# Layer-1 attention of a two-layer transformer block: a head pair's later projection chunks placed inside the pair, and the output bias added in layer 0's feed-forward

**Profile.** How to read it: one execution, slowest core, us unless ns; L and a number is a source line. 1 busy time by engine, 2 the same in 40 slices (tenths; PEclk the granted TensorE clock), 3 DMA queues, 4 the chain that set the end, 5 groups by cost and what they waited for, 6 DMA issues and landing times. The chain is left out here.

```text
span 1833.8 us, 32845 instructions; the slowest of 8 cores (1819.1 to 1833.8 us)
## 1 busy us (share of the span) xinstructions
PE 1695.2 (92%) x10940; PEld 780.7 (43%) x10940; DVE 1174.0 (64%) x2109; ACT 882.5 (48%) x1948; POOL 113.7 (6%) x211
## 2 busy tenths in 40 slices
PE   5889899888999999999999999887889999999999
PEld 2333333333444444444454444433434443444444
DVE  3667767683552654534678888888857888773432
ACT  2556565652111001111226888787857878762321
POOL 1000000000000000000000111100620000000000
PEclk9999999998999999999999999997999999999999
DMA  9401112227883569760006888985124222332341
GB/s 228 96 13 59 59 59 70 73 55 159 243 228 82 186 202 239 232 154 1 1 1 85 115 105 116 127 119 91 36 97 157 70 80 77 108 127 97 110 138 46
DMA packets 191410, 198.95 MB, mean 108 GB/s; under 512 B 125200, under 2 KB 165264, under 8 KB 182672
## 3 DMA queue, kind: packets, MB, share of 16 engines
q1 hardware_dynamic: 176384, 164.22, 32.9%
q0 software_dynamic: 14864, 32.64, 11.8%
HBM read 166.53 MB, written 33.55 MB: 109 GB/s over the span
## 5 line engine op out<-in xcount | busy, mean ns | idle before, releaser
L830 PE MATMUL banks<-lnT,wgu 128*128 128x512 bf16 x1536 | 336.6, 382 | 1.6 <-PEq L278 1.6
L1732 PE MATMUL banks<-q1T,t 128*128 128x512 bf16 x1088 | 225.3, 366 | 12.9 <-DVE g1a L1868 12.4
L830 PEld LDWEIGHTS banks<-lnT,wgu 128*128 128x128 bf16 x1536 | 151.2, 99 | 185.7 <-issue 7.7
L892 ACT ACTIVATE f0si<-banks 128x1024 bf16<-128x1024 f32 x48 | 49.2, 1024 | 362.2 <-PE banks L830 362.2
L1758 PE MATMUL banks<-g1t,q1T 128*128 128x512 fp8e4 x896 | 193.6, 379 | 0.0
L936 DVE TENSOR_TENSOR f0hT<-f0si,banks 128x1024 bf16<-128x1024 bf16 x48 | 58.6, 1222 | 180.6 <-PE banks L830 180.3
L1732 PEld LDWEIGHTS banks<-q1T,t 128*128 128x128 fp8e4 x1088 | 98.5, 98 | 139.2 <-issue 32.5
L1260 PE MATMUL banks<-lnT,wqk 128*128 128x512 bf16 x496 | 133.9, 384 | 1.9 <-ACT a1qT L1398 0.9
L1758 PEld LDWEIGHTS banks<-g1t,q1T 128*128 128x128 bf16 x896 | 87.7, 98 | 105.7
L1411 ACT ACTIVATE a1pp<-banks,a1nm 128x192 bf16<-128x192 f32 x248 | 103.1, 427 | 46.1 <-DVE a1nm L1502 29.7
L517 ACT ACTIVATE a0bq<-banks,a0qb 128x1024 bf16<-128x1024 f32 (+3 forms) x128 | 96.9, 790 | 52.8 <-PE banks L421 52.4
(11 more groups left out here) (237 smaller groups left out, 2849.2 us busy)
## 6 DMA issues: line engine op xcount, KB each, us to landing
f0wst<-g1w_d SPq DMA_DIRECT2D x48, 1024.0 KB, 6.0
a0wst<-g1w_d SPq DMA_DIRECT2D x32, 512.0 KB, 3.6
q1T<-hs_scr SPq DMA_DIRECT2D x7, 2048.0 KB, 9.1
hs_scr<-g1hsp SPq DMA_DIRECT2D x26, 512.0 KB, 3.2
wgu<-f0wgu_d POOLq DMA_DIRECT2D x24, 512.0 KB, 6.6
xs<-x SPq DMA_DIRECT2D x8, 1024.0 KB, 12.1
t_scr<-f0wt SPq DMA_DIRECT2D x32, 256.0 KB, 3.4
xo<-xs SPq DMA_DIRECT2D x16, 512.0 KB, 8.9
```

What stands on the lines that cost most here:

```text
L830: mm = t.matmul(R[:, k % 4, 512 * n2:512 * (n2 + 1)], wgu[:, cc % 3, x, j, :], lnT[:, j, t0 + 512 * n2:t0 + 512 * (n2 + 1)], start=(j == 0 ...
L1732: mm = t.matmul(hc[:, n % 2, a:b], t1[:, (c + 16) % NC, j, :], q1T[:, j, a:b], start=(j == 0), stop=(j == ND - 1))
```

**Old kernel.**

| | before |
|---|---|
| time, median of 3 runs | 1833.04 us (1832.99 to 1833.12) |
| the profiled execution's own time | 1835.47 us |
| span of its slowest core | 1833.8 us |
| spans of the 8 cores | 1819.1 to 1833.8 us |
| PE, DVE, ACT busy in the span | 92%, 64%, 48% |
| mean granted TensorE clock of the slowest core | 0.973 |
| the 16 bias adds | from 941.1 us to 967.3 us |
| exponentials of block 0's row | pair 0 from 968.8 us, the last of pair 7 at 1254.8 us |

**Reference program.**

```python
x = x + _L0_attn_ref(_layernorm(x), ...)
x = x + _L0_ffn_ref(_layernorm(x), ...)        # (silu(x Wg^T) * (x Wu^T)) Wd^T
x = x + _L1_attn_ref(_layernorm(x), ...)
x = x + _L1_ffn_ref(_layernorm(x), ...)

def _L1_attn_ref(x, Wq, bq, Wk, bk, Wv, bv, Wo, bo, global_indices):
    q, k, v = proj(Wq, bq), proj(Wk, bk), proj(Wv, bv)
    ...
    out_rows = softmax(gq @ k^T * scale) @ v          # the global blocks' own rows
    out_local = softmax(qb @ kw^T * scale) @ vw       # kw, vw: blocks n-1, n, n+1
    out_gk = softmax(qb @ gk^T * scale) @ gv          # gk, gv: the global blocks
    final = out_local + out_gk
    final = final.at[:, :, global_indices].set(out_rows)
    ...
    return ctx @ Wo.T + bo
```

**Patch.** Ahead of pair 0 only q0, k0, v0, k3, v7, v1 and v2 are made (the first three still in the block before). The function `pieces` lists what is laid between the items of pair p: its own k1, q1, k2, q2 and q3 (with v3 to v6 in pairs 0, 2, 4 and 6, and v0, v7, v1, v2 of the next two pairs in pairs 1, 3 and 5), and then q0, k0 and k3 of pair p+1. That makes 12 chunks in each of pairs 0 to 6 and 5 in pair 7. Block 0's row comes after the tiles in pairs 0 to 6, and after tile 7 in pair 7; its transposes and its product with v follow in the next pair. Scores and products wait for the chunks that they read. The bias of tiles 0 to 13 is added in the down projection of layer 0's feed-forward, behind the norm of the tiles that `F0_BIAS` names; tiles 14 and 15 get it at the start of the attention. Weight loads, and the buffers of the row, are placed to suit.

```diff
+F0_BIAS = {5: (0, 1, 2), 6: (3, 4), 7: (5, 6), 8: (7,), 9: (8,), 10: (9,), 11: (10,), 12: (11,), 13: (12,), 15: (13,)}
...
                         norm_dve_apply(v, N, xs, lsc, it[1], it[1])
+                        for ti in F0_BIAS.get(it[1], ()):
+                            if ti == 0:
+                                v.wait_ge(l_c, 64)
+                            v.tensor_tensor(xs[:, ti, :], xs[:, ti, :], bo[:, :], ALU.add)
...
+A1_TILES = [tuple(range(18))] * 7 + [tuple(range(8)) + (16, 17) + tuple(range(8, 16))]
...
-    for c in range(4):
-        out += [("P", "q", 0, c, 0, ND), ("B", 4 * c), ("P", "k", 0, c, 0, ND), ("B", 4 * c + 1),
-                ("P", "v", 0, 2 * c, 0, ND), ("B", 4 * c + 2), ("P", "v", 0, 2 * c + 1, 0, ND), ("B", 4 * c + 3)]
-    items = [(p, m) for p in range(8) for m in (16, 17) + tuple(range(NT))]
+    out += [("P",) + x + (0, ND) for x in (("q", 0, 0), ("k", 0, 0), ("v", 0, 0), ("k", 0, 3), ("v", 0, 7),
+                                           ("v", 0, 1), ("v", 0, 2))]
+    out[3:3] = [("B", 14)]
+    out[5:5] = [("B", 15)]
+    items = [(p, m) for p in range(8) for m in A1_TILES[p]]
     fill, n = [], 0
+
+    def pieces(p):
+        own = [("k", p, 1), ("q", p, 1), ("k", p, 2), ("q", p, 2)]
+        if p % 2 == 0 and p < 7:
+            own += [("v", p // 2, 3), ("q", p, 3), ("v", p // 2, 4), ("v", p // 2, 5), ("v", p // 2, 6)]
+        else:
+            own += [("q", p, 3)]
+        if p in (1, 3, 5):
+            own += [("v", (p + 1) // 2, c) for c in (0, 7, 1, 2)]
+        if p < 7:
+            own += [("q", p + 1, 0), ("k", p + 1, 0), ("k", p + 1, 3)]
+        return own
...
+    row_at = {p: (A1_ITEMS * (p + 1), A1_ITEMS * (p + 1) + 2) for p in range(6)}
+    last = 7 * A1_ITEMS
+    row_at[6], row_at[7] = (last, last + 1), (last + 10, last + 11)
...
-            if m == 16:
-                fill = []
-                for c in range(4 if p < 7 else 0):
-                    todo = [("P", "q", p + 1, c), ("P", "k", p + 1, c)]
-                    if p < 6:
-                        todo.append(("P", "v", p // 2 + 1, 4 * (p % 2) + c))
-                    fill += [x + (j, j + 2) for x in todo for j in range(0, ND, 2)]
+            x = i % A1_ITEMS
+            pace = 33 if p < 7 else 13
+            if x == 0:
+                fill = [("P",) + y + (j, j + 2) for y in pieces(p) for j in range(0, ND, 2)]
                 n = len(fill)
...
-        elif i >= 7 * A1_ITEMS + A1_LAG + 4:
-            finish(i - 7 * A1_ITEMS - A1_LAG - 4)
+        if last + 7 <= i < last + 14:
+            finish(i - last - 7)
+        elif i >= last + 16:
+            finish(i - last - 9)
...
                         _, pr, m = it
+                        for x in {0: (("k", 0), ("k", 3), ("q", 0)), 3: (("k", 1),), 4: (("q", 1),),
+                                  7: (("k", 2),), 8: (("q", 2),), 12: (("q", 3),)}.get(m, ()):
+                            pj_out(t, banked[("P", x[0], pr, x[1])])
...
+                        if pr % 2 == 0:
+                            for c in {0: (0, 1, 2, 7), 5: (3,), 7: (4,), 9: (5,), 11: (6,)}.get(m, ()):
+                                pj_out(t, banked[("P", "v", pr // 2, c)])
```

More of the change, by code:

```diff
@@ L1009, in part, with row_values @@
             out.append(fill.pop(0))
+    def row_values(pr):
+        while fill and fill[0][4] > 0:
+            out.append(fill.pop(0))
+        out.extend([("A", pr, 0), ("A", pr, 1)])
+    row_at = {p: (A1_ITEMS * (p + 1), A1_ITEMS * (p + 1) + 2) for p in range(6)}
+    last = 7 * A1_ITEMS
+    row_at[6], row_at[7] = (last, last + 1), (last + 10, last + 11)
     for i in range(len(items) + A1_LAG):
@@ L1026, in a1_order @@
                 out.append(("G", p, m))
-            if p < 7:
-                part(min(n, (2 * (i % A1_ITEMS) + 1) * n // 33))
+            part(min(n, (2 * x + 1) * n // pace))
         if 0 <= i - 1 < len(items):
             pr, mr = items[i - 1]
-            if mr == 17:
+            if mr < 16:
+                out += [("X", pr, mr), ("T", pr, mr)]
+        for pr in range(8):
+            f, rx = row_at[pr]
+            every = 2 if pr < 6 else 1
+            if i == f:
                 out.append(("F", pr))
-            elif mr < 16:
-                out += [("X", pr, mr), ("T", pr, mr)]
-            if mr == 0:
+            if i == rx:
                 out.append(("RX", pr))
-            if mr in (1, 3, 5, 7):
-                out.append(("RT", pr, (mr - 1) // 2))
+            if i > rx and (i - rx) % every == 0 and (i - rx) // every <= 4:
+                out.append(("RT", pr, (i - rx) // every - 1))
         if i < len(items):
@@ L1044, in a1_order @@
                 out.append(("V", pr, mr))
[L1045 to L1050, removed]
-        elif i >= 7 * A1_ITEMS + A1_LAG + 4:
-            finish(i - 7 * A1_ITEMS - A1_LAG - 4)
+            if mr == 7 and 0 < pr < 7:
+                row_values(pr - 1)
+        if i in (last + 7, last + 16):
+            row_values(6 if i == last + 7 else 7)
+        if i < len(items):
+            part(min(n, (2 * x + 2) * n // pace))
+        if last + 7 <= i < last + 14:
+            finish(i - last - 7)
+        elif i >= last + 16:
+            finish(i - last - 9)
     finish(NT - 2)
@@ L1085, in emit_l1attn @@
     n_pre = 16
-    last_qk = [banked[("P", "k", pr, 3)] for pr in range(8)]
-    first_v = banked[("P", "v", 0, 7)]
     n_proj = sum(it[0] == "P" for it in users)
     def item(pr, m):
-        return A1_ITEMS * pr + (m + 2) % A1_ITEMS
+        return A1_ITEMS * pr + A1_TILES[pr].index(m)
     def scores_free(e, pr, m, x):
@@ L1110, in emit_l1attn @@
         gv = sb("gv", [128, 512], BF16)
-        row = [place(nc, p + f"row{i}", kb, [128, T], BF16) for i, kb in enumerate((104, 108, 32))]
-        rowT = [place(nc, p + f"rowT{i}", kb, [128, T], BF16) for i, kb in enumerate((108, 68, 36))]
-        row, rowT = [row[0]] * 6 + row[1:], [rowT[0]] * 6 + rowT[1:]
+        row = [place(nc, p + f"row{i}", kb, [128, T], BF16) for i, kb in enumerate((104, 108, 68, 32))]
+        rowT = [place(nc, p + f"rowT{i}", kb, [128, T], BF16) for i, kb in enumerate((108, 64, 36))]
+        row, rowT = [row[0]] * 5 + row[1:], [rowT[0]] * 5 + [rowT[1]] * 2 + rowT[2:]
         lx = [place(nc, p + f"lx{i}", kb, [128, D], F32) for i, kb in enumerate((120, 112, 40))]
@@ L1166, in projections @@
                 def projections(pr):
-                    g.wait_ge(s_pj, signalled[("P", "k", pr - 2, 3)] + 1)
+                    g.wait_ge(s_pj, signalled[("P", "q", pr - 2, 3)] + 1)
                     if pr in (3, 5):
-                        g.wait_ge(s_pj, signalled[("P", "v", (pr - 1) // 2 - 1, 7)] + 1)
+                        g.wait_ge(s_pj, signalled[("P", "v", (pr - 1) // 2 - 1, 6)] + 1)
                     for q in range(8):
-                        if 16 * (pr - 2) + q > 3:
-                            g.wait_ge(s_av, 16 * (pr - 2) + q - 3)
+                        g.wait_ge(s_av, 16 * (pr - 2) + q + 6)
                         x, j = q // 4, 2 * (q % 4)
@@ L1181, in output_weights @@
                 def output_weights(j0, av):
+                    g.wait_ge(s_ar, 8)
                     for j in range(j0, j0 + 4):
@@ L1298, in _ @@
                         _, pr, m = it
[L1299 to L1303, removed]
+                        pj_out(t, banked[("P", "k", pr, 2)])
                         for c in range(2):
@@ L1346, in _ @@
                         n = banked[("A", pr, 0)]
-                        t.wait_ge(l_rt, 64 * pr + 32 * (k + 1))
+                        if k == 0:
+                            t.wait_ge(l_rt, 64 * (pr + 1))
                         if k == 0:
@@ L1427, in _ @@
                             s.wait_ge(l_rt, 64 * pr)
+                            s.wait_ge(s_ar, 2 * pr)
                         c = m - 16
```

**Forecast.** The prediction took TensorE and VectorE, both full, to bound the stretch ahead of pair 0. Opening stretch, bias adds, pair 6 and pair 7 summed as 1833 - 17.5 + 0.5 + 0.5 + 2 = 1818.5 us, range 1811 to 1826.

**Effect.** Slower: a run takes 3.2% more time than it did.

The change made the kernel slower. It took 1885.64 us (median of 4 runs), against 1833.01 us before; the ratio is 1.0323 with an interval of 1.0238 to 1.0409. The forecast was 1818.5 us. In one of the four runs after (1910.75 us), and in many runs of the experiments, some cores ran at a lower granted clock and took longer; the runs in which that is strongest are left out of every ratio, and the rest of it widens the intervals and puts this ratio above that of the two medians (1.0287).

A forecast was written before the change was run, and what follows sets the result against it.

The forecast's parts named there:

- nothing for the row's new place in pairs 0 to 5: Layer-1 attention, pairs 0 to 5: moving block 0's row was charged with no time at all.
- The opening stretch: Layer-1 attention ahead of pair 0, about 941 to 967 us: some 17 to 18 us were to leave it.
- The bias adds, "at most 1 us lost": Fourteen adds, 17.1 us, moved to VectorE in the down projection: expected to be hidden, at most 1 us lost.
- Pair 6, "0 to 1 us": Pair 6 of layer-1 attention: four more chunks were to cost 0 to 1 us, as it already took 41 us.
- pair 7, "2 us": Pair 7: five more chunks, 9.3 us at full clock, were mostly to find room; 2 us charged.
- The way to the other side: Eight pairs: scores and products wait for chunk evictions, about 2.6 us each; 21 us return, 1840 us; slower by over 0.2%: 0.04.

**Why the prediction was wrong.**

**The main cause.** The change moved block 0's row behind the tiles, but left its product with v "behind tile 7", which now comes two items earlier in the pair. There it stands two items and not four behind the last DMA transpose that it reads, and TensorE waits for it: 34.0 us in eight waits in the profile after, against 0.5 us before. Behind the waits the tile pipeline refills, and the granted clock is lower, 0.90 in place of 0.99 from the first tile of pair 0 to that of pair 7. With the products of pairs 0 to 5 put two items later, and nothing else changed, six pairs took 248.8 us in place of 290.1 us. With those of pairs 6 and 7 later too, no difference from the kernel before the change could be told (ratio 1.0045, 0.998 to 1.0109). And in the kernel before, the product put two items earlier, alone, cost 2.1% (ratio 1.021, 1.0096 to 1.0324). That the same distance costs more in the changed kernel, 6.9 us a pair and not 4.0 us on the same core, is not explained.

**The step that failed: "nothing for the row's new place in pairs 0 to 5".** The prediction charged the move of the row with zero. It measured some 47 us over pairs 0 to 6 (on one core 328.5 us, against 281.9 us with all row products later and 281.4 us before the change), more than any term of the sum. The code shows how: the change ties the row's transposes to the item count, and the product to the name of a tile whose item count had changed by two.

**Why a 4 us wait costs more than 4 us.** TensorE runs its matmuls in order, so the scores of the next tiles stood behind the product. In pair 2 no matmul runs from 1066.9 to 1070.9 us, while the product waits. VectorE and ScalarE were busy for 3.41 and 3.23 us in the 10 us behind one such wait, and for over 8 us in the 10 us ahead. Two chunk matmuls then took 1.03 us in place of 0.61 us, with the granted clock of those 10 us at 0.69, a mixture of 2.4 GHz and 1.2 GHz. The Trainium skill says in "TensorE: Matmul & The Clock Gate", section "Step-by-step: what each phase is for", that only weight loads are pulled ahead and that "The MATMULs themselves stay in program order"; the trace agrees, by those four microseconds.

In the ten microseconds from the product on, the granted clock was 0.78, 0.69, 0.70, 0.71 and 0.83 in pairs 1 to 5, where the product had waited 3.1 to 4.5 us, and 1.00 in pair 6, where it had waited 2.0 us. The same page of the Trainium skill, section "HAM oscillation — how this bites in real kernels", describes a kernel whose clock falls anew at every wait for a DMA; here the trace agrees for five of the six waits. The clock fell in other places of the pairs too, to 0.66 from 990 to 1000 us, behind a wait of 1.9 us for the row's exponentials. With the products of pairs 0 to 5 later it was 1.00 on one core, from the first tile of pair 0 to that of pair 7, so those falls went with the waits.

**The opening stretch.** The prediction took 17 to 18 us from it. On one core, from the first chunk made there to pair 0's first tile, it went from 29.3 us to 8.1 us, 21.2 us less, and 3.8 of these are the row (from its first scores to those of the tile), which no longer stands ahead of it. So this term was right. Its count of matmuls had a slip without effect: the 55 for q and k in its rows hold seven of pair 1's first chunk, and six chunks are 48. The first tile itself came 18.1 us earlier on that core, since 3.1 us were lost ahead of the stretch.

**The bias adds, "at most 1 us lost".** Too small. VectorE's idle time in the down projection was counted as a sum, but the adds stand in its order ahead of the next tile's eviction and norm, and TensorE waited 2.8 us for a normalised tile. The granted clock then fell, to 0.66 over ten microseconds in which it was 1.00 before, on the same core. The bias moved alone made the kernel 0.29% slower (0.08% to 0.5%), about 5 us.

**Pair 6, "0 to 1 us", and pair 7, "2 us".** Both too small. The prediction read pair 6 as 41 us long with its 8 chunks, from a window drawn by hand; from its first tile to pair 7's it took 38.1 us, and the first five pairs of that core, with 12 chunks each, 40.1 to 40.9 us. With 12 chunks and the row products out of the way it took 40.7 us, against 38.5 us before on the same core. Pair 7's tiles took 82.2 us against 59.5 us. Of these 22.7 us, 12.4 went with the later products; 10.3 us stayed. One row stands among these tiles now and none did before; ahead of pair 0, before, a row's scores held the first tile up by 3.8 us. The rest isn't the chunks' matmuls: with 35 of the 40 matmuls of pair 7's own chunks left out, and the row products later, the tiles took 71.7 us and not 69.8 us, though at a lower clock, 0.81 and not 0.93. What sets it, the row's place in the middle of the pair or the order of the output projection around it, stays open.

**The way to the other side** that the prediction named was chunks due within their own pair, 2.6 us in each, a figure without a row behind it. It isn't what happened: TensorE's waits for evictions of q, k and v chunks in the pairs were 0.5 us in all after the change, less than before (5.8 us for k alone). The kernel lost at an instruction that the prediction did not look at.

**What to carry to other kernels.**

When a stage is put in another place of a software pipeline, count the distance, in items, of every producer and consumer of it, above all across a DMA: an anchor such as "behind tile 7" silently changes its distance when the tiles are renumbered. A wait on an engine that works in order costs more than itself, since what feeds the other engines stands behind it and the clock may fall; here 3.0 us of waiting added 4.0 us to a pair in one kernel. What helped was to let the consumer come later. Sending its four transfers in consecutive items also removed the six waits, but the kernel stayed 1.9% above the one before, and the waits for the other transfers of that queue grew (ScalarE's from 4.7 to 14.0 us).

**What the runs showed of the hardware that was not expected.**

A change of two items in one small product, 32 matmuls that take 1.06 us, moved an eight-core kernel by about 2%, and did so in both directions: 2.1% longer with the product two items earlier in the kernel before, and from 3.2% to 1.3% above that kernel with six of the eight products two items later in the changed one. Leaving out 7.7 us of matmul work in pair 7 (an estimate: 35 matmuls of 0.22 us, from the 336.7 us of 1536 matmuls of the same width) did not make it faster: over the eight cores the granted clock of that stretch was 0.79 to 0.81 and not 0.88 to 0.95, and it took 70.9 to 73.8 us and not 69.3 to 72.6 us. So in this pair, which is bound by waits, the matmuls that filled them took no time that can be seen, and the clock was higher with them.
